# One head group scored from fp32 strips and seven from float32r halves restacked by DMA, with the second batch's projections between the tiles

## What was changed

One group of the first batch (NATIVE) is scored as before from fp32 strips. For the seven others, q and k are cut into a high half (12 low bits cleared) and a low half; DMAs restack the four products' operands (high/low of q by high/low of k) into 32 rows for each head, and one float32r matmul scores a tile, with one bf16 filler matmul a quad in front. The projections of q, k and v of the second batch stand between the tiles. Splitting, normalising, adding, and choosing experts of the first batch go to GpSimd at fixed quads; z's sums of squares come from VectorE's bn_stats and no longer from ScalarE; the gate uses a tanh of the two largest logits' difference; gating of the first batch stands inside the tiles. Warming matmuls ahead of the tiles drop from 48 to 20. The tables of tile numbers (ACT_AT, DVE_AT, PE_AT, POOL_AT, ACT_UNIT, PE_STEP) are reset.

```diff
+PARTS = 2
+TERMS = 4
+ROWS = TERMS * DH
+PAIRS = [(0, 0), (0, 1), (1, 0), (1, 1)]
+NATIVE = [(0, 0)]
...
+PV_TICK = {q: J * q + 11 for q in range(QUADS)}
+PV_TICK.update({17: 85, 18: 86})
+PV_AT = {tick: q for q, tick in PV_TICK.items()}
...
+                sp.wait_ge(high_done, b + 1)
+                sp.wait_ge(low_done, b + 1)
+                for g in range(G):
+                    if (b, g) in NATIVE:
+                        continue
+                    for n, (cq, ck) in enumerate(PAIRS):
+                        step = PARTS + ck - cq
+                        sp.dma_start(qks[n:P:TERMS, b, g].bitcast(F32),
+                                     halves[g:P:G, b, cq:PARTS + ck + 1:step]).then_inc(stacked[b][g], 16)
...
+            def normalise(kind, b):
+                pool.wait_ge(rstd_done[kind], b + 1)
+                for t in range(T):
+                    nc.gpsimd.tensor_scalar(xn[:, b, t], xr[:, b, t], mv[:, b, t, 0:1], rstd[:, b, t:t + 1],
+                                            ALU.subtract, ALU.mult).then_inc(xn_done[kind], 1)
+
+            def split_low(b):
+
+                pool.wait_ge(high_done, b + 1)
+                nc.gpsimd.tensor_tensor(halves[:, b, 1:2 * PARTS:PARTS], left[:, b], halves[:, b, 0:2 * PARTS:PARTS],
+                                        ALU.subtract).then_inc(low_done, 1)
...
+            def self_add(b):
+                pool.wait_ge(gelu_done, T * b + T)
+                nc.gpsimd.tensor_tensor(xr[:, b], xr[:, b], gz[:, b], ALU.add).then_inc(added, 1)
+
+            def halve_main():
+
+                pool.wait_ge(w1_cut, 1)
+                nc.gpsimd.tensor_copy(w1mh[:], keyT[:, 1])
+                nc.gpsimd.tensor_tensor(w1ml[:], w1[:, 0:H], keyT[:, 1], ALU.subtract).then_inc(w1_halved, 1)
+
+            def scale_main():
+
+                pool.wait_ge(gates_ready, 1)
+                pool.wait_ge(ld_w2, 32)
+                nc.gpsimd.tensor_scalar(w2_main[:], w2[:, 0:H], a_sb[:, 0:1], None, ALU.mult).then_inc(main_scaled, 1)
+
+            def halve_x3(b):
+
+                pool.wait_ge(x3_cut, b + 1)
+                nc.gpsimd.tensor_copy(x3h[:, b], keyT[:, b])
+                nc.gpsimd.tensor_tensor(x3l[:, b], x3T[:, b], keyT[:, b], ALU.subtract).then_inc(x3_halved, 1)
+
+            def choose(b, k):
+
+                pool.wait_ge(top_done, b + 1)
+                e = pool.value_load(top_i[0:1, b, k:k + 1], min_val=0, max_val=E - 1)
+                nc.gpsimd.tensor_copy(b1s[:, b, k], rest_sb[:, bass.ds(e * C + REST["b1"][0] + C, C)])
+                nc.gpsimd.tensor_tensor(w2s[:, b, k], w2[:, bass.ds(e * H + H, H)],
+                                        gate[:, b, k:k + 1].broadcast_to([P, H]), ALU.mult)
+                pool.wait_ge(w1e_cut, 2 * b + k + 1)
+                nc.gpsimd.tensor_copy(w1sh[:, b, k], spare[:, b, k])
+                nc.gpsimd.tensor_tensor(w1sl[:, b, k], w1[:, bass.ds(e * H + H, H)], spare[:, b, k],
+                                        ALU.subtract).then_inc(chosen[b][k], 1)
...
+            def gate_tanh(b):
+
+                act.wait_ge(lead_done, b + 1)
+                nc.scalar.activation(lead[:, b, 1:2], lead[:, b, 0:1], ACT.Tanh, scale=0.5).then_inc(tanh_done, 1)
...
+            def spread_keys(n):
+
+                b, g = NATIVE[n]
+                dve.wait_ge(in_group_done, 1)
+                dve.wait_ge(k_done, b + 1)
+                nc.vector.tensor_scalar(kz[:, n], left[:, b, 1], in_group[:, g:g + 1], None, ALU.mult).then_inc(kz_done, 1)
+
+            def split_high(b):
+
+                dve.wait_ge(k_done, b + 1)
+                dve.wait_ge(q_done, b + 1)
+                nc.vector.tensor_scalar(halves[:, b, 0:2 * PARTS:PARTS].bitcast(I32), left[:, b].bitcast(I32), HIGH_BITS,
+                                        None, ALU.bitwise_and).then_inc(high_done, 1)
...
+            def copy_oT(b, half):
+                dve.wait_ge(pv_done, (b + 1) * G * T)
+                cols = slice(S // 2 * half, S // 2 * half + S // 2)
+                nc.vector.tensor_copy(oT[:, b, cols], bank[OT_BANK[b]][:, cols]).then_inc(oT_done[half], 1)
+
+            def z_stats(b, half):
+
+                dve.wait_ge(z_mm, 2 * b + half + 1)
+                for n in range(4):
+                    row = 4 * half + n
+                    last = nc.vector.bn_stats(zst[:, b, 2 * row:2 * row + 2].rearrange("p r c -> p (r c)"),
+                                              bank[Z_BANK[b][half]][:, D * n:D * n + D])
+                return last
+
+            def z_small(b, last):
...
             norm_last_values()
-            gating(0)
-            norms(1)
+            for k in range(2):
+                cut_expert(0, k)[1].then_inc(w1e_cut, 1)
+            copy_oT(1, 0)
+            copy_oT(1, 1)
+            z_stats(1, 0)
+            z_small(1, z_stats(1, 1))
...
+            def project_k(b):
+                pe.wait_ge(xT_done["self"], b + 1)
+                pe.matmul(bank[K_BANK[b]][:], wqk[:, 1], xT[:, b], start=True, stop=True).then_inc(k_mm, 1)
+
+            def project_q(b):
+                if b:
+                    pe.wait_ge(v_done, 1)
+                pe.matmul(bank[Q_BANK[b]][:], wqk[:, 0], xT[:, b], start=True, stop=True).then_inc(q_mm, 1)
+
+            def project_v(b):
+                if b:
+                    pe.wait_ge(q_done, 2)
+                for t in range(T):
+                    last = pe.matmul(bank[V_BANK[b]][:, D * t:D * t + D], xT[:, b, P * t:P * t + P], rw("wv"),
+                                     start=True, stop=True)
+                last.then_inc(v_mm, 1)
...
-            warm(WARM[6])
+            project_k(0)
+            project_q(0)
 
             def tile_scores(i):
                 b, g, kt, j = tile_of(i)
+                native = (b, g) in NATIVE
                 if i == 0:
-                    pe.wait_ge(raw_done, 2 * B)
-                if i % (T * J) == 0:
-                    pe.wait_ge(kz_done, G * b + g + 1)
-                if i == NSC - 1:
-                    pe.wait_ge(v_done, B)
+                    pe.wait_ge(q_done, 1)
+                if i == SCORE_BANK.index(K_BANK[0]):
+                    pe.wait_ge(k_done, 1)
+                if i % (T * J) == 0 and native:
+                    pe.wait_ge(kz_done, NATIVE.index((b, g)) + 1)
+                if i % (T * J) == 0 and not native:
+                    pe.wait_ge(stacked[b][g], 16 * TERMS)
                 if i >= NSC:
                     pe.wait_ge(exp_done, i - NSC + 1)
+                dst = bank[SCORE_BANK[i % NSC]][:]
                 rows = slice(BAND * j, BAND * j + BAND)
-                pe.matmul(bank[SCORE_BANK[i % NSC]][:], kz[rows, b, g, P * kt:P * kt + P], left[rows, b, 0],
-                          start=True, stop=True).then_inc(score_mm, 1)
+                if native:
+                    pe.matmul(dst, kz[rows, NATIVE.index((b, g)), P * kt:P * kt + P], left[rows, b, 0],
+                              start=True, stop=True).then_inc(score_mm, 1)
+                else:
+                    if j < FILLERS:
+
+                        pe.matmul(dst, warm_src[:, 0:P], warm_src[:], start=True, stop=True)
+                    pe.matmul(dst, qks[rows, b, g, 1, P * kt:P * kt + P], qks[rows, b, g, 0],
+                              start=True, stop=True).then_inc(score_mm, 1)
...
+                if i == PE_AT["values0"]:
+                    pe.wait_ge(prep_done, 1)
+                    project_v(0)
+                if i == PE_AT["transposes"]:
+                    transposes("self", 1)
+                if i == PE_AT["k1"]:
+                    project_k(1)
+                if i == PE_AT["q1"]:
+                    project_q(1)
+                if i == PE_AT["values1"]:
+                    project_v(1)
+                if i in PV_AT:
+                    values(PV_AT[i])
```

More of the change, by code:

```diff
@@ L111, in block_kernel @@
         keyT = sb("keyT", [P, B, S])
-        early = sb("early", [P, 2, B, 2, S])
-        left = early[:, 0]
-        w2s = early[:, 1]
+        left = sb("left", [P, B, 2, S])
+        late = sb("late", [P, 8, S])
+        halves = late[:].rearrange("p (b c) q -> p b c q", b=B)
+        hid = late[:, 0:4]
+        w2s = late[:, 4:8].rearrange("p (b k) h -> p b k h", b=B)
         x3h, x3l = sb("x3h", [P, B, S], F32R), sb("x3l", [P, B, S], F32R)
@@ L241, in _ @@
             for b in range(B):
+                sp.wait_ge(high_done, b + 1)
[7 more added lines that the diff above has]
+                                     halves[g:P:G, b, cq:PARTS + ck + 1:step]).then_inc(stacked[b][g], 16)
+            for b in range(B):
                 sp.wait_ge(res_done, b + 1)
@@ L273, in norm_values @@
                 if quad == 0:
-                    pool.wait_ge(v_done, B)
                     pool.wait_ge(const_done, 3)
+                if quad % (G * T) == 0:
+                    pool.wait_ge(v_done, b + 1)
                 if b:
@@ L291, in _ @@
+            rstd_of("cross0", 0)
+            rstd_of("cross0", 1)
```

(173 more changed lines are left out.)

208 lines of the change are left out of this document (97 added, 111 removed).

## The computation

```python
x = x + xattn0(layernorm(x), ctx, ctx)        # 32 context keys
# L0_ffn: q, k, v = split_heads(x @ Wq), split_heads(x @ Wk), split_heads(x @ Wv)
scores = jnp.einsum('bqd,bkd->bkq', q, k) / jnp.sqrt(D)
attn = jax.nn.softmax(scores, axis=-1)        # over the queries
out = jnp.einsum('bkq,bkv->bqv', attn, v)
z = gelu(l2norm(l2norm(out @ Wo) @ Wff))      # x = x + z
x = x + xattn1(layernorm(x), ctx, ctx)
# L1_ffn: gelu(x @ W1 + b1) @ W2 for the main net and the 2 of 8 experts that
# the batch's mean logits choose; x = x + a*main + (1-a)*experts
```

## Where the time went without the edit

| what | value |
|---|---|
| time before, median of 3 | 217.1 us (215.64 to 218.23) |
| profiled execution | 217.01 us, span 215.2 us |
| busy: PE, VectorE, ScalarE, GpSimd | 195.9, 136.8, 134.5, 52.8 us |
| first score matmul / last maximum in the chain of waits | 32.83 / 152.32 us |
| granted TensorE clock, 60 to 100 us / 100 to 120 us | 1.00 / 0.74 |
| pause in the chain ("issue") at 96.84 us | 6.47 us |

### Its profile

The page is one execution under the profiler, slowest core; times in us unless marked ns, Lnnn a source line. Parts: engine busy times, 40 slices in busy tenths (PEclk is TensorE's granted clock), DMA queues, the critical chain, the costliest instruction groups (busy, mean ns, idle before and its releaser), DMA issues.

```text
span 215.2 us, 2970 instructions
## 1 busy us (share of the span) xinstructions
PE 195.9 (91%) x970; PEld 94.4 (44%) x970; DVE 136.8 (64%) x359; ACT 134.5 (62%) x336; POOL 52.8 (25%) x85
## 2 busy tenths in 40 slices
PE   6998898999999999999599999979677798989993
PEld 2854363332223223242042333221265776869983
DVE  2698536757777989768965788782876324583001
ACT  3111245948889897888994977862857466654421
POOL 4701100424433442440462332262001101000000
PEclk9999999589999999999856999985999699999999
DMA  6799600000000000000000000000000000001001
GB/s 181 213 349 308 179 0 0 0 0 2 3 0 0 0 0 5 0 0 2 2 3 0 0 2 0 3 0 0 0 0 2 3 0 0 0 5 49 0 0 49
DMA packets 6081, 7.29 MB, mean 34 GB/s; under 512 B 553, under 2 KB 3506, under 8 KB 6066
## 3 DMA queue, kind: packets, MB, share of 16 engines
q1 hardware_dynamic: 6066, 7.11, 11.1%
HBM read 6.59 MB, written 0.52 MB: 33 GB/s over the span
## 4 chain that ended last, share of the span: by engine, by line
PE 74%; DVE 9%; ACT 7%; issue 5%; POOL 2%; DMA 1%; DVEq 1%; ACTq 0%; POOLq 0%
PE bank L779 29%; PE bank L791 13%; PE bank L860 10%; PE bank L718 6%; DVE neg_max L545 3%; PE bank L701 3%; PE bank L840 2%; PE bank L842 2%; PE bank L841 2%; PE bank L689 2%; ACT L373 1%; ACT ex L334 1%; PE bank L752 1%; DMA first_sb<-in_first 1%; PE bank L857 1%
## 5 line engine op out<-in xcount | busy, mean ns | idle before, releaser
L334 ACT ACTIVATE ex<-bank,neg_max 128x512 f32<-128x512 f32 x128 | 86.2, 688 | 25.6 <-DVE neg_max L545 25.2
L545 DVE TENSOR_REDUCE neg_max<-bank 128x1 f32<-128x512 f32 x128 | 80.3, 683 | 31.5 <-PE bank L779 31.5
L779 PE MATMUL bank<-early,kz 32*128 32x512 f32 x256 | 75.6, 715 | 1.3 <-ACT ex L334 1.3
L280 POOL TENSOR_TENSOR rsum<-sums,minus_one 128x4 f32<-128x4 f32 x31 | 31.3, 1010 | 71.5 <-ACT ex L334 71.5
L779 PEld LDWEIGHTS bank<-early,kz 32*128 32x128 f32 x256 | 26.0, 202 | 46.3 <-ACT ex L334 37.9
L791 PE MATMUL bank<-ex,vn 128*32 128x512 f32 x256 | 37.7, 667 | 1.9 <-POOL vn L282 1.9
L334 ACT ACTIVATION_READ_ACCUMULATOR ex<-bank,neg_max 128x1 f32 x128 | 26.2, 205 | 0.0
L373 ACT ACTIVATE hid<-bank,b1s 128x512 f32<-128x512 f32 x16 | 10.9, 687 | 12.7 <-PE bank L842 12.7
L791 PEld LDWEIGHTS bank<-ex,vn 128*32 128x32 f32 x256 | 5.3, 113 | 30.3 <-issue 22.5
L860 PE MATMUL bank<-early,hid 128*128 128x128 f32 x128 | 17.4, 280 | 0.9 <-ACT hid L373 0.9
L860 PEld LDWEIGHTS bank<-early,hid 128*128 128x128 f32 x128 | 16.1, 191 | 2.8 <-ACT hid L373 1.8
(11 more groups left out here) (147 smaller groups left out, 180.3 us busy)
## 6 DMA issues: line engine op xcount, KB each, us to landing
w<-in_w1e SPq DMA_DIRECT2D x1, 2048.0 KB, 10.7
xr<-in_x SPq DMA_DIRECT2D x2, 256.0 KB, 3.8
xT<-in_xt SPq DMA_DIRECT2D x2, 256.0 KB, 4.2
out<-xT SPq DMA_DIRECT2D x2, 256.0 KB, 2.3
rest_sb<-in_rest SPq DMA_DIRECT2D x1, 471.0 KB, 4.5
w<-in_w1m SPq DMA_DIRECT2D x1, 256.0 KB, 5.1
w<-in_w2m SPq DMA_DIRECT2D x1, 256.0 KB, 11.1
first_sb<-in_first SPq DMA_DIRECT2D x1, 161.0 KB, 2.2
```

The lines of the kernel that those rows point to most:

```text
L280: nc.gpsimd.tensor_tensor(rsum[:, a:z], sums[:, a:z], minus_one[:], ALU.pow).then_inc(rsum_done, 1)
L334: nc.scalar.activation(ex[:, i % NE], bank[SCORE_BANK[i % NSC]][:], ACT.Exp, bias=neg_max[:, i:i + 1], scale=-1.0, accum_out=sums[:, i:i + ...
L545: nc.vector.tensor_reduce(neg_max[:, i:i + 1], bank[SCORE_BANK[i % NSC]][:], AX.X, ALU.min).then_inc(max_done, 1)
L779: pe.matmul(bank[SCORE_BANK[i % NSC]][:], kz[rows, b, g, P * kt:P * kt + P], left[rows, b, 0], start=True, stop=True).then_inc(score_mm, 1)
```

## Expected

With float32r scores ScalarE was to bound the tiles, 101 us in place of 119.5. From 217.1 us, 8 for the earlier start, 18.5 for the tiles and 4 behind them came off: 186.6, predicted as 187 us, range 177 to 200.

## Timing with the edit

The edit saved 5.6% of the run time.

The changed kernel takes 205.6 us (median of 4, 203.3 to 210.8), the kernel before 217.1 us on the same chip: ratio 0.944, 95% interval 0.934 to 0.954. It is faster by 11.5 us where 30 were forecast, and outside the stated range. Executions of the changed kernel differ more than those of before, and the mean clock granted to TensorE differs with them, by the records 0.87 of full speed in the longest and 0.93 in the shortest; the ratio leaves out the longest.

What follows compares the result with a forecast made beforehand.

Steps and rivals of the forecast that it cites:

- The pace of the tiles: In the 128 score tiles: the pace passes from TensorE to ScalarE, 0.67 us a tile, 86 us for all.
- The earlier start: Ahead of the tiles: they could begin after the first batch's two evictions instead of at 32.8 us, about 8 us earlier.
- The restacking DMAs: Before the restacked halves are first needed: 16 tiles, some 12 us, should cover the split and the four transfers.
- The insertions: Between the tiles: copies, key and value evictions, and GELU with table loads add about 11 us to ScalarE's pace.
- The fp32 group: Within the tiles: the group still scored in fp32 and single stalls together add about 4 us.
- The end: Behind the tiles: one batch's gating no longer stands ahead of the other's norms, taking 4 us off 63.
- The strongest way to the other side: Less busy TensorE keeps a low clock through the tiles: 136 us there, about 220 us in all; slower was given 0.04.
- cold duration: In the low-clock case: five matmuls of 0.43 us each and 1.87 us of values give 4.0 us a quad.

## Afterwards

### Why the prediction was right in direction and wrong in size

The main cause of the measured gain: seven of eight head groups are scored by one float32r matmul in place of an fp32 one, so that ScalarE and no longer TensorE paces the tiles. With all groups put back to fp32 strips, without the filler, and the rest of the change kept, the kernel took 226.2 us against 205.6 us, more than before. By position in the traces, 8.6 of the 11.9 us of span are the earlier start of the tiles and 3.7 us the tiles themselves, while the end gave back 0.4 us; the earlier start was not tried alone. The main cause of what is missing from the forecast 30 us: the first batch's later blocks, inserted between the second batch's tiles, hold the tiles up 15.4 us in the second half (54.0 us for tiles 76 to 127 with them, 38.6 us with them moved behind the tiles), where I had charged all insertions of the whole stage with about 11 us.

**The pace of the tiles: right where nothing is inserted.** I said that ScalarE would pace them at 0.67 us. From tile 24 to 76 they took 35.3 us, 0.68 us each, after 40.8 us before, and ScalarE's idle time there nearly vanished. The Trainium skill, "FP8 and Floating Point Precision", section "TensorE Precision Notes", counts four passes through the array for true fp32. The trace agrees with the direction: the key projection, fp32 with 512 columns, took 1.07 us, a float32r matmul of 512 columns 0.23 us in the hidden units.

**The earlier start: right.** I said 8 us; the first score matmul came at 24.25 us and not 32.83 us. The restacking DMAs (28, with a median of 2.1 us from issue to landing) are no releaser of any wait of TensorE in the trace, as I had assumed.

**The insertions: this is the step that failed.** "Work put between the tiles adds about 11 us" counted ScalarE's own instructions. They are some 6.4 us of the second half's 15.4 (two table loads of 1.28, GELU 1.14, copies, keys, exponential and gate 2.7 us); the other 9.0 us is waiting. Each engine works in the program's order: VectorE does layer norm and gate ahead of a maximum that is due, GpSimd normalises for 3.1 us ahead of reciprocal sums that are due, and ScalarE stands 2.4 us for the transposes of the normalised rows. The trace of the kernel before had shown the size: its tiles 76 to 127, with the first batch's blocks between them, took 57.1 us, where the 0.784 us a tile of its tiles 24 to 76 give 40.0 us. Which engine does a step matters little: with the two late normalisations moved from GpSimd (3.1 us each) to VectorE the kernel took 205.0 us, and the tiles as a whole 114.4 us after 114.6 us. Raising the clock did not help either: with 22 bf16 matmuls added between the last 16 tiles and nine ahead of all tiles the granted clock from 120 to 140 us was 1.00 in place of 0.66, and tiles 112 to 127 took 18.8 us in place of 18.2 us. The added matmuls themselves delayed TensorE there, so what the low clock alone costs in these tiles stays open.

**The fp32 group: too small by half.** I allowed about 4 us for the fp32 group and single stalls together. Tiles 0 to 16 alone took 18.4 us where ScalarE's pace gives 10.7 us, 7.7 us more (1.2 us of it ScalarE's copies), with a quad of strips at 3.42 us, half speed, and the clock low from about 26 to 40 us. TensorE had stood idle 1.85 us before the first strip; in the kernel before, 19 warming matmuls stood there. With nine matmuls in that pause the kernel took 200.2 us (198.3 to 203.5), and in its trace the clock was low from about 31 to 38 us and these tiles took 16.7 us. That the matmuls did this is not shown: with the first batch's chain moved behind the tiles and no matmul added the clock was low over the same stretch, and these tiles took 16.5 us. How much of the 5.4 us is the matmuls' stays open too: the traced execution, the longest, shows 1.7 us up to tile 16, and the nine together with the 22 late ones took 203.5 us, the late ones alone 205.5 us, a difference of 2 us.

**The end: nothing came.** I took 4 us off the 63 us behind the tiles because the gate no longer stands ahead of the second batch's norms. It stayed 63.3 us. In the trace the reciprocal norm begins 9.5 us after the last exponential's end, 10.4 before, although the combining matmuls in between took 3.78 us at the low clock, 1.99 us before. From there to the halved input of the hidden units it is 26.8 us after 23.7 us before, and from that to the end 25.7 us after 27.9 us. Of the 3.1 us lost, 2.2 us lie ahead of the next reciprocal root: ScalarE's GELU begins 2.5 us after the norm in place of 1.0 us, behind the activation of a hidden unit and a table load. With the two sets of matmuls added the norm came 7.2 us after the last exponential, but behind the halved input the clock was then 0.57 from 174 to 178 us, and the way to the end took 27.3 us. This was read from traces and not tried.

**The strongest way to the other side,** 220 us through a low clock in all tiles, did not come: one filler matmul a quad was enough. Without it the clock was 0.73 and 0.61 from 40 to 80 us, with it 1.00, and the kernel took 212.7 us, 4 to 7 us more, still less than before. The Trainium skill, "TensorE: Matmul & The Clock Gate", section "Part 1: The HAM clock gate (the "warmup" mystery)", says that the default state is throttled and that activity releases it. The trace agrees with that so far. The price was a little high: I had said 4.0 us a quad at the low clock, 3.6 us of it without the filler, and 21 tiles without it at a clock of 0.51 took 0.82 us each, 3.3 us a quad. The 0.43 us that I took as a cold duration stands at 193 us, where the clock was 1.00; at 170.1 us of the same trace, at 0.50, two such matmuls took 0.43 us each, so the figure was right by luck.

The sum: from first score matmul to last maximum I said 101 us and it was 115.8 us (+14.8), the start brought 0.6 us more than said, the end 4.4 us less: 186.6 + 14.8 - 0.6 + 4.4 = 205.2 us. Set against ScalarE's pace, the exponentials lost 7.7 us in tiles 0 to 16, 2.0 us from there to 76, and 19.8 us behind, where I had allowed 15 us in all.

### What to carry to other kernels

Work that is inserted into a pipelined loop is priced by the waits that it makes on every engine, each in its own fixed order, and not by its instructions on the engine that paces the loop; a stretch without insertions beside one with them shows the difference, and the trace of the kernel before often has both. When a faster matmul hands the pace to another engine, look what TensorE does in the new slack: one spare matmul in each round kept the granted clock up and was worth 4 to 7 us of 212.7 us. Spare matmuls are not free where TensorE stands between other engines' steps: with 22 of them the clock was up, and the transposes that ScalarE waited for came 8.8 us after tile 112 in place of 7.3 us. And before an edit is called the cause of a change in the clock, look whether the clock did the same in a run without the edit.

### What had not been expected of the hardware

The scatter of one kernel's time goes with the granted clock of its executions, by the records of the runs: the changed kernel took 203.3, 205.5, 205.7 and 210.8 us at mean clocks of 0.932, 0.916, 0.899 and 0.869, the kernel before 217.0 to 217.4 us at 0.937 in six of seven executions of one series. The mean clock alone does not give the time, though: with the late matmuls an execution at 0.949 took 203.4 us, with the nine ahead of the tiles one at 0.939 took 198.3 us. And a float32r score loses its lead at the low clock: without the filler, 21 tiles at a clock of 0.51 took 0.82 us each, against 0.784 us with fp32 strips before, where the clock was 1.00 from 60 to 100 us; tiles 24 to 76 as a whole, at a mean of 0.77, still ran at 0.73 us each.
